# Tap products on 64x32 tiles of the array, with image 0's taps between the last two f pairs

## The edit

A tap product now takes 64 rows and 32 columns of the array. The 128 rows are split into two halves t (two channels and their shifts each), so each product handles two channels, and eight tiles (two row halves, four column quarters) stand in place of two. An image has 64 products instead of 32; the weight matrix is half as wide and ScalarE and VectorE fill it in two masked passes instead of four. The row halves go to different PSUM banks, and one signal tells that both are done, where there was one for each half. `write_f` sends two DMAs for an image instead of one, to put the channels in the new order. The taps of image 0 are issued between f pairs 6 and 7. Constants in the host part follow the new layout.

```diff
-WIDE = WCOL * 4
+WIDE = WCOL * 2
...
-        def wgroup(n, g, r):
-            return wbuf[n % 2][0:KROWS, g * WIDE + r * 64:g * WIDE + (r + 1) * 64]
-
-        def wchannel(n, c4):
-            cols = wbuf[n % 2][0:KROWS, :].rearrange("p (k t o c) -> p k t o c", t=2, o=16, c=2)
-            return cols[:, :, c4 // 2, :, c4 % 2]
+        def wgroup(n, t, g, r):
+            return wbuf[n % 2][64 * t:64 * t + 64, g * WIDE + r * 32:g * WIDE + (r + 1) * 32]
+
+        def wchannel(n, c):
+            return wbuf[n % 2][0:KROWS, :].rearrange("p (k o c) -> p k o c", o=16, c=2)[:, :, :, c]
...
-                m = 64 * (n % 2)
-                sp.dma_start(bass.AP(fd, n * IMG, [[PLANE, CM], [CM * PLANE, SPLIT], [1, PLANE]]),
-                             slots[n // 2][m:m + CM, :].rearrange("p (h f) -> p h f", h=SPLIT)).then_inc(s_fw[n], 16)
+                for t in range(2):
+                    m = 64 * (n % 2) + 32 * t
+                    sp.dma_start(bass.AP(fd, n * IMG + 16 * SET * t, [[PLANE, 32], [2 * SET, SPLIT], [1, PLANE]]),
+                                 slots[n // 2][m:m + 32, :].rearrange("p (h f) -> p h f", h=SPLIT)).then_inc(s_fw[n], 16)
...
                 if n >= 2:
-                    act.wait_ge(s_tap, 2 * (n - 2) + 2)
-                for c4 in range(4):
-                    ins = act.activation(wchannel(n, c4), taps_of(n), ACT.Relu, scale=mask4[:, c4:c4 + 1])
+                    act.wait_ge(s_tap, n - 1)
+                for c in range(2):
+                    ins = act.activation(wchannel(n, c), taps_of(n), ACT.Relu, scale=mask2[:, c:c + 1])
...
-            def transpose_half(n, h):
-                i = 2 * n + h
-                dve.wait_ge(s_tap, i + 1)
+            def transpose_half(n, t):
+                i = 2 * n + t
+                dve.wait_ge(s_tap, n + 1)
...
             f_pair(6)
-            f_pair(7)
-
-            def taps(n, h):
-                i = 2 * n + h
-                if h == 0:
-                    pe.wait_ge(s_cp[n % 2], 48 * (n // 2 + 1))
-                    if n == 0:
-                        pe.wait_ge(s_w0, 2)
-                        pe.wait_ge(s_fb, 1)
-                    else:
-                        pe.wait_ge(s_w, n)
-                if i == 1:
+
+            def taps(n):
+                pe.wait_ge(s_cp[n % 2], 48 * (n // 2 + 1))
+                if n == 0:
+                    pe.wait_ge(s_w0, 2)
+                    pe.wait_ge(s_fb, 1)
                     pe.wait_ge(s_fev, 6)
-                if i >= 3:
-                    pe.wait_ge(s_t1, i - 2)
+                else:
+                    pe.wait_ge(s_w, n)
+                    pe.wait_ge(s_t1, 2 * n - 1)
                 for s in range(4):
                     for r in range(2):
-                        for j in range(2):
-                            g = 8 * h + 2 * s + j
-                            o = LEAD + g * PLANE + r * PITCH
-                            rhs = fc[n % 2][0:KROWS, o:o + 8 * PITCH].rearrange("p (k w) -> p k w", w=PITCH)[:, :, 0:16]
-                            mm = pe.matmul(pt[i % 3][64 * j:64 * j + 64, 128 * s:128 * s + 128], wgroup(n, g, r), rhs,
-                                           start=(r == 0), stop=(r == 1), tile_position=(0, 64 * j))
+                        for j in range(4):
+                            for t in range(2):
+                                g = 4 * s + j
+                                o = LEAD + g * PLANE + r * PITCH
+                                rhs = fc[n % 2][64 * t:64 * t + 64, o:o + 8 * PITCH].rearrange(
+                                    "p (k w) -> p k w", w=PITCH)[:, :, 0:16]
+                                mm = pe.matmul(pt[(2 * n + t) % 3][32 * j:32 * j + 32, 128 * s:128 * s + 128],
+                                               wgroup(n, t, g, r), rhs, start=(r == 0), stop=(r == 1),
+                                               tile_position=(64 * t, 32 * j))
                 mm.then_inc(s_tap, 1)
...
+            taps(0)
+            f_pair(7)
             for n in range(N):
-                taps(n, 0)
-                taps(n, 1)
+                if n:
+                    taps(n)
```

More of the change, by code:

```diff
@@ L58 @@
 for _name, _n in (("gmat", 128), ("fw", 256), ("sel", KROWS), ("mask16", GROUPS), ("wk", WCOL), ("bk", WCOL),
-                  ("on", WCOL), ("mask4", 4), ("mix", 6), ("cb", 1), ("yb", 1), ("fb", NC2), ("wb", NC2)):
+                  ("on", WCOL), ("mask2", 2), ("mix", 6), ("cb", 1), ("yb", 1), ("fb", NC2), ("wb", NC2)):
     COLS[_name] = slice(_at, _at + _n)
@@ L79, in build @@
         fc = [sb(f"fc{b}", [128, COPY]) for b in range(2)]
-        reg = sb("reg", [128, 3072 + WALL + 96])
+        reg = sb("reg", [128, 5216])
         yt = reg[:, 0:1024]
@@ L100, in build @@
         sel, mask16 = cst[0:64, COLS["sel"]], cst[0:64, COLS["mask16"]]
-        wkc, bkc, onc, mask4 = (cst[0:KROWS, COLS[k]] for k in ("wk", "bk", "on", "mask4"))
+        wkc, bkc, onc, mask2 = (cst[0:KROWS, COLS[k]] for k in ("wk", "bk", "on", "mask2"))
         wv, wot = reg[:, 3672:4184], reg[:, 4184:4696]
@@ L211, in write_f @@
                 sp.wait_ge(s_fev, n // 2 + 1)
-                m = 64 * (n % 2)
-                sp.dma_start(bass.AP(fd, n * IMG, [[PLANE, CM], [CM * PLANE, SPLIT], [1, PLANE]]),
-                             slots[n // 2][m:m + CM, :].rearrange("p (h f) -> p h f", h=SPLIT)).then_inc(s_fw[n], 16)
+                for t in range(2):
+                    m = 64 * (n % 2) + 32 * t
+                    sp.dma_start(bass.AP(fd, n * IMG + 16 * SET * t, [[PLANE, 32], [2 * SET, SPLIT], [1, PLANE]]),
+                                 slots[n // 2][m:m + 32, :].rearrange("p (h f) -> p h f", h=SPLIT)).then_inc(s_fw[n], 16)
             def copies(n):
-                sp.wait_ge(s_fw[n], 16)
+                sp.wait_ge(s_fw[n], 32)
                 if n >= 2:
-                    sp.wait_ge(s_tap, 2 * (n - 2) + 2)
+                    sp.wait_ge(s_tap, n - 1)
                 for k in range(3):
@@ L428, in taps @@
                 if n == 1:
-                    act.wait_ge(s_fw[4], 16)
-                    act.wait_ge(s_fw[5], 16)
+                    act.wait_ge(s_fw[4], 32)
+                    act.wait_ge(s_fw[5], 32)
                     act.wait_ge(s_smm, 2)
                 if n >= 2:
-                    act.wait_ge(s_tap, 2 * (n - 2) + 2)
-                for c4 in range(4):
-                    ins = act.activation(wchannel(n, c4), taps_of(n), ACT.Relu, scale=mask4[:, c4:c4 + 1])
+                    act.wait_ge(s_tap, n - 1)
+                for c in range(2):
+                    ins = act.activation(wchannel(n, c), taps_of(n), ACT.Relu, scale=mask2[:, c:c + 1])
                 ins.then_inc(s_w, 1)
@@ L486, in _ @@
             act.wait_ge(s_p0, 1)
-            for c4 in (3,):
-                ins = act.activation(wchannel(0, c4), taps_of(0), ACT.Relu, scale=mask4[:, c4:c4 + 1])
-            ins.then_inc(s_w0, 1)
+            act.activation(wchannel(0, 1), taps_of(0), ACT.Relu, scale=mask2[:, 1:2]).then_inc(s_w0, 1)
             store_f(5)
@@ L630, in _ @@
             dve.wait_ge(s_p0, 1)
-            for c4 in (0, 1, 2):
-                ins = dve.tensor_scalar(wchannel(0, c4), taps_of(0), mask4[:, c4:c4 + 1], 0.0, ALU.mult, ALU.max)
-            ins.then_inc(s_w0, 1)
+            dve.tensor_scalar(wchannel(0, 0), taps_of(0), mask2[:, 0:1], 0.0, ALU.mult, ALU.max).then_inc(s_w0, 1)
             dve.wait_ge(s_smm, 2)
@@ L638, in _ @@
             dve.wait_ge(s_fb, 1)
-            def transpose_half(n, h):
-                i = 2 * n + h
-                dve.wait_ge(s_tap, i + 1)
+            def transpose_half(n, t):
+                i = 2 * n + t
+                dve.wait_ge(s_tap, n + 1)
                 if n == 0:
-                    dve.wait_ge(s_fw[0], 16)
-                    dve.wait_ge(s_fw[1], 16)
+                    dve.wait_ge(s_fw[0], 32)
+                    dve.wait_ge(s_fw[1], 32)
                 else:
                     dve.wait_ge(s_y2, n)
-                dve.transpose(yt[:, h * HALF:(h + 1) * HALF], pt[i % 3]).then_inc(s_t1, 1)
+                dve.transpose(yt[:, t * HALF:(t + 1) * HALF], pt[i % 3]).then_inc(s_t1, 1)
             def order_image(n):
@@ L653, in order_image @@
                     for q in range(2, 6):
-                        dve.wait_ge(s_fw[q], 16)
+                        dve.wait_ge(s_fw[q], 32)
                 else:
@@ L880 @@
     wk, bk, on = (np.zeros((128, 2, 4, 2, 2), np.float32) for _ in range(3))
-    mask4 = np.zeros((128, 4), np.float32)
-    for c4 in range(4):
-        for ph in range(4):
-            for e in range(6):
-                p = 4 * (8 * ph + 4 * (e % 2) + c4) + e // 2
-                mask4[p, c4] = 1.0
-                for r in range(2):
-                    for rho in range(4):
-                        for sig in range(2):
-                            dy, dx = ph + 4 * r - rho, e - sig
-                            if 0 <= dy <= 4 and 0 <= dx <= 4:
```

(29 more changed lines are left out.)

## The program it belongs to

```python
f = relu(einsum('nchw,oc->nohw', gn(x), cw) + conv_b)      # 64 channels
g = relu(einsum('nc,oc->no', gn(x).mean((2, 3)), cw) + conv_b)
K_img = g[:, :, None] * wk + kernel_b                      # 5x5 taps of each image and channel
gk = relu(a * K_img + b * K_img.mean(0) + c)
y1 = depthwise_5x5(f, gk) + adap_bias                      # each image has its own taps
y2 = depthwise_3x3_dilated_by_2(f, gk2) + atrous_bias
x = x + einsum('nchw,oc->nohw', concat(y1, y2), fuse_w) + fuse_b
x = x + block_attention(gn(x))                             # reduces to one vector per inner window
```

## The kernel as it stood

| | before |
|---|---|
| median time | 203.13 us |
| the profiled execution: time, span | 201.97 us, 200.2 us |
| granted TensorE clock, mean | 0.979 |
| busy share: TensorE, VectorE, ScalarE, GpSimd | 81%, 75%, 63%, 47% |
| busy share between 60 and 180 us: TensorE | 100% |
| VectorE busy, 140 to 180 us | 34.39 of 40 us |
| share of the 16 DMA engines, 60 to 100, 100 to 140, 140 to 180 us | 0.80, 0.59, 0.92 |
| tap products (L814): records, mean | 1024, 273 ns |
| fusion products (L826): records, mean | 128, 603 ns |

### Its profile

How to read it: one execution, slowest core, us unless ns; L and a number is a source line. 1 busy time by engine, 2 the same in 40 slices (tenths; PEclk the granted TensorE clock), 3 DMA queues, 4 the chain that set the end, 5 groups by cost and what they waited for, 6 DMA issues and landing times.

```text
span 200.2 us, 3852 instructions
## 1 busy us (share of the span) xinstructions
PE 162.3 (81%) x1376; PEld 101.6 (51%) x1376; DVE 150.0 (75%) x342; ACT 126.5 (63%) x241; POOL 93.2 (47%) x139
## 2 busy tenths in 40 slices
PE   0001596968889999999999999999999999999530
PEld 0001321412543786587577586587586586684330
DVE  0197957979392179899899789899789899789930
ACT  2668469989535854695695495695495695553720
POOL 8801805350409431404419557428857427429260
PEclk9999999999999999999999999999999999999965
DMA  6999999999999558779614559874989995992966
GB/s 196 407 413 408 409 410 408 408 404 282 188 339 199 89 178 262 152 231 281 201 47 163 172 231 275 278 272 162 350 347 291 377 367 183 341 362 80 332 233 227
DMA packets 24786, 54.84 MB, mean 274 GB/s; under 512 B 1856, under 2 KB 14912, under 8 KB 23232
## 3 DMA queue, kind: packets, MB, share of 16 engines
q1 hardware_dynamic: 24352, 54.14, 81.1%
q10 hardware_dynamic: 416, 0.46, 0.8%
HBM read 32.80 MB, written 21.79 MB: 273 GB/s over the span
## 4 chain that ended last, share of the span: by engine, by line
PE 71%; DVE 13%; issue 5%; DMA 4%; POOL 4%; DVEq 0%; ACTq 0%; ACT 0%; POOLq 0%
PE pt L814 29%; PE pf L826 27%; PE pf L751 7%; DVE sm L526 6%; DMA cw<-cw_t_dram 4%; PE px L851 2%; PE pt L751 2%; POOL sm L289 2%; DVE bs L675 1%; POOL fc L308 1%; PE pf L776 1%; DVE sm L529 1%; DVE xs L692 1%; PE px L731 1%; DVE xs L666 1%
## 5 line engine op out<-in xcount | busy, mean ns | idle before, releaser
L458 ACT ACTIVATE junkt<-xs,sm 128x1024 bf16<-128x1024 f32 x31 | 35.6, 1149 | 39.5 <-DVE xs L666 39.5
L826 PE MATMUL pf<-reg,cst 128*128 128x512 f32 x128 | 58.8, 603 | 0.0
L666 DVE SCALAR_TENSOR_TENSOR xs<-pf,cst,xs 128x1024 f32<-128x1024 f32 x31 | 39.5, 1273 | 7.0 <-PE pf L826 7.0
L410 ACT ACTIVATE wa<-xs 128x1024 bf16<-128x1024 f32 x28 | 29.3, 1053 | 10.3 <-DMA xs<-x_dram 10.3
L826 PEld LDWEIGHTS pf<-reg,cst 128*128 128x128 f32 x128 | 23.0, 190 | 24.9 <-issue 24.4
L321 POOL TENSOR_TENSOR pre<-cst,sv 128x512 f32<-128x512 f32 x15 | 15.9, 1058 | 40.2 <-ACT reg L435 21.6
L648 DVE STREAM_TRANSPOSE reg<-pt 128x512 f32<-128x512 f32 x32 | 22.9, 717 | 14.8 <-issue 7.6
L814 PEld LDWEIGHTS pt<-fc,wa 128*64 128x64 f32 x512 | 27.9, 136 | 5.9 <-issue 5.9
L814 PEld LDWEIGHTS pt<-fc,reg 128*64 128x64 f32 x512 | 27.9, 136 | 5.3 <-issue 5.3
L814 PE MATMUL pt<-fc,wa 128*64 128x128 f32 x512 | 29.7, 273 | 0.0
L814 PE MATMUL pt<-fc,reg 128*64 128x128 f32 x512 | 29.7, 273 | 0.0
(11 more groups left out here) (102 smaller groups left out, 133.9 us busy)
## 6 DMA issues: line engine op xcount, KB each, us to landing
xs<-x_dram SPq DMA_DIRECT2D x16, 1024.0 KB, 18.8
fc<-fd SPq DMA_DIRECT2D x48, 306.0 KB, 4.1
out_dram<-xs SPq DMA_DIRECT2D x8, 1024.0 KB, 5.5
out_dram<-xs SPq DMA_DIRECT2D x16, 256.0 KB, 4.4
out_dram<-xs SPq DMA_DIRECT2D x8, 512.0 KB, 3.7
fd<-own SPq DMA_DIRECT2D x10, 306.0 KB, 7.2
fd<-reg SPq DMA_DIRECT2D x6, 306.0 KB, 11.2
cst<-columns_dram ACTq DMA_DIRECT2D x1, 320.0 KB, 4.3
```

Source lines behind the costliest of these rows:

```text
L410: act.activation(junkl[m % 2], plane(n, c), func, scale=scale, accum_out=dst).then_inc(s_xs, 1)
L458: act.activation(junk[m % 2], plane(n, c), ACT.Square, bias=nwb[:, c:c + 1], accum_out=accq[:, 1, m:m + 1]).then_inc(s_sq, 1)
L666: dve.scalar_tensor_tensor(out=plane(n, c), in0=pf[c][:, :], scalar=fb[:, c:c + 1], in1=plane(n, c), op0=ALU.add, op1=ALU.add, accum_out=r ...
L826: mm = pe.matmul(pf[c][:, h * HALF:(h + 1) * HALF], fw[:, 128 * c:128 * (c + 1)], y2[n % 2][:, h * HALF:(h + 1) * HALF], start=True, stop= ...
```

## Measured

Run time went down by 6.9%.

The changed kernel takes 189.87 us (median of 11 runs) against 203.19 us for the kernel before (median of 10 runs on the same chips). The ratio is 0.931, with a 95% interval of 0.926 to 0.935. The profiled execution took 187.82 us, with a span of 185.9 us. Ratios with an interval leave out executions that were longer at a lower clock; where too few others were left, medians of all are given.

A forecast was written before the change was run, and what follows sets the result against it. TensorE set the time before; VectorE's 6.7 us an image would bound the kernel after. Savings of 8 us (loop), 3 (statistics) and 1 to 2 (first taps), taken as 12, less 2 for stores, gave 193 us, range 190 to 202.

The forecast's parts named there:

- more, smaller products would be faster: Taps on TensorE: 128 quarter-array records an image take about 1.8 us instead of 3.65, all eight tiles streaming at once.
- The strongest way to a slower time: Taps on TensorE: 57 ns per record whatever the tile, so 7.3 us an image, kernel 261 us; chance of slower 0.08.
- Its milder form: Taps on TensorE: the two row groups take turns, taps stay at 3.65 us, kernel at 203 us; within 2% 0.18.
- VectorE takes over: Main loop: TensorE then needs only 5.5 us an image, so VectorE sets the time.
- the size of VectorE's work: Main loop: VectorE needs 6.7 us an image, so fourteen steady images save 0.6 us each, 8 us.
- The statistics products: Between fusions on TensorE: they vanish into TensorE's slack, saving 3 us more.
- The order of the first taps: Before the loop: image 0's taps ahead of the last f pair let VectorE start before 68.94 us, worth 1 to 2 us.
- The 2 us taken off for stores: Late in the span: 2 us deducted from the gain because stores already keep the DMA engines 92% busy.
- ScalarE's two saved passes: Mask passes on ScalarE: two of four are lost, off the path.

## Looking back

### Why the prediction was right in its mechanism and wrong in its sizes

The main cause of the outcome is that up to eight tiles of the array stream at once where two did. The tap products of an image fell from 3.65 to 1.96 us on TensorE, the engine that set the period of 7.28 us, and the loop sped up until VectorE's work of 6.39 us set it. Fourteen turns account for 13.0 of the 14.3 us between the two profiled executions.

- **That more, smaller products would be faster** was right. The prediction took a quarter of a record's time, 1.8 us for 128 records; it was 1.96 us. Its evidence, the weight loads of other products, was for two column tiles only; that the two row halves would also stream together was assumed, and came true. The reckoning can be done from rows. Weight loads of consecutive fusion records stand 0.43 us apart in the kernel before:

```profile
82.69 0.19 PEld L826 LDWEIGHTS pf<-reg,cst 128*128 128x128 f32 x1 [0.24 <-issue]
83.12 0.19 PEld L826 LDWEIGHTS pf<-reg,cst 128*128 128x128 f32 x1 [0.24 <-issue]
```

  So a record of 512 pixels streams for about 0.43 us and one of 128, by this estimate, for a quarter of that, 107 ns. Two tiles and 64 records make 3.42 us, eight tiles and 128 records 1.71, and each stretch took 0.2 us more. With the columns alone split, four tiles and 128 records make 3.42 us again, and that kernel took 3.65 us an image and 1.005 of the time before. So neither the shorter weight load nor the narrower product brought anything; the rows had to be split as well. The split of both pays because rows and columns are cut along the same channels. In an old product each row held weights for one channel of four and masked zeros for the other three; now it is one of two, so twice the records do the work on four times the tiles. The Trainium skill says in "TensorEngine Tiling (Array Packing)", Key Properties, that different tiles can load weights and multiply in parallel. By that, 64x32 tiles may run eight at a time; the trace agrees, with 15.3 ns a record (1.96 us / 128), a seventh of the 107 ns, so seven of them on average.

- **The strongest way to a slower time**, a price of 57 ns for every record and so 261 us, fell with the kernel that splits the columns alone: its 128 records took 28.5 ns each. Its milder form, that the two row halves take turns and the taps stay at 3.65 us, fell with the changed kernel's own 1.96 us.

- **That VectorE takes over** was right and is shown from both sides for the plain turns. With its block sums cut to an eighth, the changed kernel turned in 5.59 us, TensorE's own period, and fell from 0.931 to 0.900 of the time before (by two of four executions; the traced one lost the gain again in other turns). The same cut left the kernel before at 1.002. The Trainium skill says in "TensorEngine Tiling (Array Packing)", PSUM Bottleneck, that after TensorE gets faster the copy out of PSUM may become the bottleneck. The trace agrees in kind: VectorE now has the chain, and its two transposes out of PSUM (0.7 us each) and two additions that read PSUM (1.2 us each) make 3.8 of its 6.39 us.

- **The step that failed is the size of VectorE's work**, put at 6.7 us from a period of 7.51 us less 0.82 us of waits. It is 6.39 us. These are the rows of the kernel before, a plain turn first (79.66 to 86.94 us) and then an addition of the turn that the 7.51 us are from:

```profile
79.66 0.72 DVE L648 STREAM_TRANSPOSE reg<-pt 128x512 f32<-128x512 f32 x1
...
81.41 0.72 DVE L648 STREAM_TRANSPOSE reg<-pt 128x512 f32<-128x512 f32 x1 [0.40 <-PE pt L814]
...
85.03 1.28 DVE L666 SCALAR_TENSOR_TENSOR xs<-pf,cst,xs 128x1024 f32<-128x1024 f32 x1 [0.27 <-PE pf L826]
...
86.94 0.72 DVE L648 STREAM_TRANSPOSE reg<-pt 128x512 f32<-128x512 f32 x1
...
105.39 1.28 DVE L666 SCALAR_TENSOR_TENSOR xs<-pf,cst,xs 128x1024 f32<-128x1024 f32 x1
```

  Two things are in the error. The 7.51 us are a turn with a statistics product, while the 7.3 us that the work was taken from are a plain turn; the plain turn less its own waits is 7.28 - 0.40 - 0.27 = 6.61 us. The other 0.22 us are lost by the subtraction itself. It takes each instruction to its full end, but one that is ready starts before the one ahead of it has ended. After the addition at 105.39 us VectorE counts as idle from 106.69 us on, 1.30 us after the start; back to back, the next addition starts 1.18 us after the first (81.09 to 82.27 in the changed kernel). Each wait thus hides about 0.1 us of VectorE's pipelining. A loop turn gave 7.28 - 6.39 = 0.89 us, not 0.6, which is 3.8 us over thirteen turns.

- **The statistics products were said to vanish in TensorE's slack, for 3 us.** They did not. In the kernel before, the loop of 104.77 us holds 3.4 us beyond its plain turns (a first turn of 6.75 us and thirteen of 7.28). In the changed kernel 3.0 us stay beyond 5.73 us and thirteen turns of 6.39. TensorE arrives at the product before ScalarE's squares are there and stands still, with the fusion queued behind it. Its timeline at the product of images 4 to 7, and then the stretches around it (busy us of TensorE, its weight loads, VectorE, ScalarE, GpSimd; granted clock, DMA share, GB/s):

```profile
119.25 2.13 PE L807 MATMUL pt<-fc,reg 64*32 64x128 f32 x128
123.73 0.53 PE L834 MATMUL px<-sm,cst 128*128 128x16 f32 x2 [2.35 <-issue]
124.09 5.21 PE L820 MATMUL pf<-reg,cst 128*128 128x512 f32 x8
129.24 2.03 PE L807 MATMUL pt<-fc,wa 64*32 64x128 f32 x128
```

```profile
121.00:124.00 3.00, 0.66 (x24) 0.42 (x5) 3.00 (x7) 2.82 (x5) 0.25 (x2) 0.96 1.04 423
124.00:127.00 3.00, 3.00 (x6) 1.45 (x6) 2.32 (x6) 1.18 (x5) 2.33 (x5) 0.50 0.80 272
```

  TensorE was busy 0.66 of 3 us, its granted clock then stood at 0.50, which is 1.2 GHz, and the fusion took 5.2 us instead of 3.7. VectorE waited 1.28 us for it. With the products issued behind the fusion, the same loop took 88.77 us, 3.0 less, but the stretch behind it 1.5 us more.

- **The order of the first taps** was given 1 to 2 us. The first transpose of image 1 came 0.9 us earlier. With the taps of image 0 put back behind the last f pair it came 1.3 us later than that, and the taps of image 1 waited 0.97 us for a PSUM bank. The size was right; the reason was a bank, not VectorE's earlier start as such.

- **The 2 us taken off for stores** were never owed. The stretch from the last image's transpose to the end is 22.1 us against 22.5, although the loop, in which stores already go out, was 13 us shorter.

- **ScalarE's two saved passes were called off the path.** Right for the plain turns: with four passes again VectorE's period stays at 6.39 us for images 1 to 5. The whole loop gets 3.4 us longer, by stops of TensorE at and inside later taps (6.3 us against 1.3) and not at the statistics products; whether the passes cause them is open.

The sum went 8 + 3 + 1 - 2 = 10 us, for 193 us. What came is 12.6 (turns, with 1.0 us in the first one) + 0.4 (statistics) + 0.9 (order) + 0.4 (end) = 14.3 us in the profiled pair, and 13.3 us between the medians, so that 189.87 us lies just under the range from 190. The sum came so near partly by luck, since its errors point both ways: 4.6 us too few for the turns and 2 us taken off for the stores against 2.6 us too many for the statistics products. With VectorE's work alone put right, 3.8 us more, it would have given 189 us.

### What to carry to other kernels

Where small products fill only part of the array, count tiles that stream at once, not products: here the time was records times streaming time over tiles, plus 0.2 us, and cutting only the columns, twice the records on twice the tiles, changed nothing. Once such a bottleneck is lifted, the next engine's period can be shorter than its old period less its waits (here by 0.2 us). Small products with a late operand that stand in TensorE's queue ahead of large ones then begin to cost. To issue them behind is worth a try; here it gave 3.0 us in the loop and took 1.5 us back at the end.

### What the runs showed of the hardware that was not expected

- Issuing is no limit at 15.3 ns a record, weight load and product together; four column tiles on the same 128 rows kept up 28.5 ns a record with loads of 109 ns, so about four loads for column tiles run side by side too.
- Within the taps, where no instruction waits for a semaphore, TensorE stood still now and then. In the changed kernel's timeline:

```profile
92.77 0.42 PE L807 MATMUL pt<-fc,reg 64*32 64x128 f32 x9
93.84 1.96 PE L807 MATMUL pt<-fc,reg 64*32 64x128 f32 x119 [0.65 <-issue]
```

  With four mask passes there is one of 2.95 us, behind which VectorE waited 2.45 us, and with short block sums four make 4.2 us. The stops fall behind the same record in different kernels (record 44 of the same image's taps in four of them) and move back by 9 records from one image to the next (109 and 100, 53 and 44), as if they came with a block of a fixed number of instructions. The queue that carries instructions has 19 packets and 0.31 MB on the page of the changed kernel against 11 and 0.18 MB before. But the kernel with the columns alone split has the same 19 packets and its TensorE, at 28.5 ns a record, never stands still between 68 and 188 us. That TensorE, at 15.3 ns a record, waits for its code is a guess; no run tells it apart.
- The changed kernel has a lower mean granted clock than the kernel before, 0.952 against 0.979. Its TensorE stands still at times; that of the kernel before never does between 60 and 180 us, and its clock is full there.
